# Normalising the tokens with channels on partitions, with the attention's exponentials, weighted sums and denominators rearranged

## What was changed

- On POOL, early: copies of the identity with the quadrant mask beside it (`ident_sums`, 128 and 4 columns) and the mask repeated over 32 columns (`same_quad`, 128 columns). After the denominators of the mask: the mean over the channels of x plus bias (five halving additions and a scaling, in `tok_q`) and, for each group, x minus its mean in `x_ctok`.
- On DVE, behind the last products: the mean of the output weights over their output channels, and the centred weights `w_out_c`.
- On PE: `centred_input` multiplies `x_ctok` by the identity, which turns it, into the bank of the turned tokens; the first group's stands ahead of the four turns of the samples, the second's behind them. `tokens_channels_first` adds the centred output weights times `sampT`, 16 multiplications a group, with the weights as the stationary side: centred tokens come out with channels on partitions. `variance` multiplies their squares by `same_quad`. `tokens_first` is the former multiplication to tokens on partitions; it now stands ahead of each group's scores. The 11 idle multiplications are gone.
- ACT squares the turned tokens of 256 columns and takes logarithm and exponential over 256 columns; DVE multiplies from PSUM straight into `lnT` (`normalise`). DVE's `tokens` and `centre` come behind `normalise`.
- `scores`: both halves of an image after one another, a semaphore step after every second image; in the second group the last two images wait for DVE's `tokens`, whose banks they overwrite. The exponentials are of 2, 2 and 4 images.
- Values: PE turns `lnT` back (`values_back`), DVE adds one from PSUM; POOL's addition goes.
- `weighted(0)`, `weighted(1)`, `att_to_tokens(0)`, `att_to_tokens(1)` in this order. `att_to_tokens` multiplies by `ident_sums`: 128 turned columns, and 4 more with the sums over each image's 32 channels. DVE's `tensor_reduce` in `attended` goes; the reciprocal is of these sums.
- Banks of several steps change. POOL's count of `late_ready` grows by one.

```diff
 WARM = {"start": 5, "group sums": 5, "squares": 4, "normalised": 1, "hats": 22, "layer norm": 5,
-        "projection weights": 1, "token norm": 11}
+        "projection weights": 1}
...
         SAMPLED, SPARE = 6, 7
-        CONV_OUT, PV = 3, 4
+        SAMP_T = (7, 1, 2, 3)
+        TOK_T, VAR_T = (5, 0), (4, 1)
+        CONV_OUT, PV = 2, 6
         SCORE = (4, 5, 6, 7, 0, 1, 2, 3)
-        SAMP_T = (7, 0, 1, 2)
-        EXPERT = (7, 6, 3, 1, 0, 6, 3, 2)
+        ATT_OUT = (0, 1)
+        LN_BACK = (4, 5)
+        EXPERT = (5, 3, 4, 1, 0, 3, 4, 2)
         EXPERT_ORDER = (0, 1, 2, 3, 4, 7, 5, 6)
-        GATE_T = 7
+        GATE_T = 5
         ACT_GATED = (3, 7)
...
             g.tensor_tensor(xt, xt, bcast(b_out_all[:, :], 1, NT), ALU.add).then_inc(x_tok_ready, 1)
+            g.tensor_scalar(ident_sums[:, 0:P], ident, 1.0, None, ALU.mult)
+            g.tensor_scalar(ident_sums[:, P:P + GI], quad_mask[:, :], 1.0, None, ALU.mult)
+            g.tensor_scalar(same_quad[:, :, :], bcast(quad_mask[:, :], 2, C), 1.0, None, ALU.mult).then_inc(late_ready, 1)
...
+            g.wait_ge(x_tok_ready, 1)
+            then(g.tensor_tensor(tok_q[:, :, 0:C // 2], xt[:, :, 0:C // 2], xt[:, :, C // 2:C], ALU.add))
+            for n in (8, 4, 2, 1):
+                then(g.tensor_tensor(tok_q[:, :, 0:n], tok_q[:, :, 0:n], tok_q[:, :, n:2 * n], ALU.add))
+            then(g.tensor_scalar(tok_q[:, :, 0:1], tok_q[:, :, 0:1], 1.0 / C, None, ALU.mult))
             for ga in range(GA):
                 t = slice(ga * GT, (ga + 1) * GT)
-                g.wait_ge(tok_normed, ga + 1)
-                g.tensor_scalar(tok_q[:, t, :], tok_ln[:, t, :], 1.0, None, ALU.add).then_inc(values_ready, 1)
-                g.tensor_scalar(tok[:, t, :], tok[:, t, :], -1.0, None, ALU.add).then_inc(values_ready, 1)
+                g.tensor_tensor(x_ctok[:, t, :].rearrange("p (h n) c -> p n h c", h=HALVES), x_tok[:, ga, :, :, :],
+                                tok_q[:, t, 0:1].to_broadcast([P, GT, C]).rearrange("p (n h) c -> p n h c", h=HALVES),
+                                ALU.subtract).then_inc(x_ctok_ready, 1)
+            for ga in range(GA):
+                t = slice(ga * GT, (ga + 1) * GT)
+                g.wait_ge(tok_centred, ga + 1)
+                g.tensor_scalar(tok[:, t, :], tok[:, t, :], -1.0, None, ALU.add).then_inc(tok_less_ready, 1)
             for ga in range(GA):
...
                 g.wait_ge(att_ready, ga + 1)
-                g.wait_ge(values_ready, 2 * ga + 2)
+                g.wait_ge(tok_less_ready, ga + 1)
                 g.tensor_tensor(tok2[:, t, :], att[:, t, :], tok[:, t, :], ALU.add).then_inc(tok2_ready, 1)
...
             add_taps(4)
+            def centred_input(ga):
+                for h in range(HALVES):
+                    i = ga * GT + h * GI
+                    pe.matmul(pbank(TOK_T[ga], P, h * P), x_ctok[:, i:i + GI, :], ident,
+                              start=(h == 0), stop=False, skip_group_check=True)
+            def tokens_channels_first(ga):
+                for h in range(HALVES):
+                    for side in range(2):
+                        for q in range(GI):
+                            ins = pe.matmul(pbank(TOK_T[ga], 64, h * P + side * 64)[q * C:(q + 1) * C, :],
+                                            w_out_c[:, 2 * side + h, :], sampT[:, ga * GI + q, :, :], start=False,
+                                            stop=(h == HALVES - 1 and side == 1), skip_group_check=True)
+                ins.then_inc(tokT_done, 1)
+            def variance(ga):
+                pe.wait_ge(late_ready, 1)
+                pe.wait_ge(sqT_ready, ga + 1)
+                pe.matmul(pbank(VAR_T[ga], HALVES * P), same_quad[:, :, :], sqT[:, ga, :], start=True, stop=True).then_inc(varT_done, 1)
             pe.wait_ge(x_proj_ready, 1)
+            pe.wait_ge(x_ctok_ready, GA)
+            centred_input(0)
             for b in range(4):
...
                              ident).then_inc(samp_T, 1)
-            pe.wait_ge(late_ready, 1)
+            centred_input(1)
+            pe.wait_ge(w_out_c_ready, 1)
             pe.wait_ge(sampT_ready, 2)
             pe.wait_ge(sampT_copied, 2)
-            for ga in range(GA):
+            tokens_channels_first(0)
+            tokens_channels_first(1)
+            variance(0)
+            variance(1)
+            def tokens_first(ga):
                 for side in range(2):
...
                 ins.then_inc(conv_out, 1)
-            keep_warm(7, WARM["token norm"])
...
                 pe.wait_ge(lnT_ready, ga + 1)
-                for h in range(HALVES):
-                    for q in range(GI):
+                for q in range(GI):
+                    if SCORE[ga * GI + q] >= CONV_OUT and ga == 1:
+                        pe.wait_ge(tok_ready, SCORE[ga * GI + q] - CONV_OUT + 1)
+                    for h in range(HALVES):
                         ins = pe.matmul(pbank(SCORE[ga * GI + q], 2 * P, h * 2 * P), lnT[q * C:(q + 1) * C, ga, h, :],
                                         lnT[q * C:(q + 1) * C, ga, :, :], start=True, stop=True)
-                ins.then_inc(scores_done, 1)
+                    if q % 2 == 1:
+                        ins.then_inc(scores_done, 1)
+            def values_back():
+                pe.wait_ge(exp_done, 1)
+                for ga in range(GA):
+                    for h in range(HALVES):
+                        ins = pe.transpose(pbank(LN_BACK[ga], P, h * P), lnT[:, ga, h, :], ident)
+                    ins.then_inc(ln_back, 1)
...
-                pe.wait_ge(exp_done, ga + 1)
-                pe.wait_ge(values_ready, 2 * ga + 1)
+                pe.wait_ge(exp_done, 2 + ga)
+                pe.wait_ge(values_ready, ga + 1)
                 for h in range(HALVES):
...
-                pe.wait_ge(attT_ready, ga + 1)
+                pe.wait_ge(first_attT_ready if ga == 0 else attT_ready, 1)
                 for h in range(HALVES):
-                    ins = pe.transpose(pbank(PV + ga, P, (HALVES + h) * P), attT[:, ga, h * P:(h + 1) * P], ident)
+                    ins = pe.matmul(pbank(ATT_OUT[ga], P + GI, h * (P + GI)), attT[:, ga, h * P:(h + 1) * P], ident_sums[:, :],
+                                    start=True, stop=True)
                 ins.then_inc(att_done, 1)
...
-            for ga in range(GA):
-                pe.wait_ge(tok_normed, ga + 1)
-                channels_first(2 - ga, tok_ln, ga).then_inc(lnT_done, 1)
-                scores(ga)
+            tokens_first(0)
+            scores(0)
+            tokens_first(1)
+            scores(1)
+            values_back()
             weighted(0)
+            weighted(1)
             att_to_tokens(0)
-            weighted(1)
+            att_to_tokens(1)
             pe.wait_ge(tok2_centred, 1)
             channels_first(2, tok_c, 0).then_inc(ln2T_done, 1)
-            att_to_tokens(1)
-            pe.wait_ge(late_ready, 4)
+            pe.wait_ge(late_ready, 5)
             router(0)
...
+            def squares_channels_first(ga):
+                act.wait_ge(tokT_done, ga + 1)
+                act.activation(sqT[:, ga, :], pbank(TOK_T[ga], HALVES * P), ACT.Square).then_inc(sqT_ready, 1)
+            def deviation_channels_first(ga):
+                act.wait_ge(varT_done, ga + 1)
+                inv_sqrt(rT[:, ga, :], rT[:, ga, :], pbank(VAR_T[ga], HALVES * P), eps[:, 0:1], 1.0 / C).then_inc(rT_ready, 1)
             def squares(ga, centred, squared):
...
-            def exp_scores(ga):
-                act.wait_ge(scores_done, ga + 1)
-                b = SCORE[ga * GI]
-                act.activation(probs[:, ga * GI:(ga + 1) * GI, :, :].rearrange("p n h s -> p (n h s)"),
-                               ps[:, b:b + GI, :].rearrange("p b j -> p (b j)"), ACT.Exp, bias=neg_bound[:, :]).then_inc(exp_done, 1)
+            def exp_scores(n0, n1):
+                act.wait_ge(scores_done, n1 // 2)
+                b = SCORE[n0]
+                act.activation(probs[:, n0:n1, :, :].rearrange("p n h s -> p (n h s)"),
+                               ps[:, b:b + n1 - n0, :].rearrange("p b j -> p (b j)"), ACT.Exp, bias=neg_bound[:, :]).then_inc(exp_done, 1)
...
             for ga in range(GA):
-                squares(ga, tok_centred, tok_squared)
-                deviation(ga, tok_summed, ga + 1, tok_rstd_ready)
+                squares_channels_first(ga)
             for ga in range(GA):
-                exp_scores(ga)
+                deviation_channels_first(ga)
+            exp_scores(0, 2)
+            exp_scores(2, 4)
+            exp_scores(4, 8)
             keep_attT()
...
             v.reciprocal(rden[:, :], den[:, :]).then_inc(rden_ready, 1)
+            v.wait_ge(late_ready, 2)
+            then(v.tensor_reduce(w_mean[:, :], w_out_bd[:, :, :], AX, ALU.add))
+            v.scalar_tensor_tensor(out=w_out_c[:, :, :], in0=bcast(w_mean[:, :], 2, C), scalar=-1.0 / C, in1=w_out_bd[:, :, :],
```

(51 more changed lines are left out.)

27 lines of the change are left out of this document (16 added, 11 removed).

## What the kernel has to compute

```python
x = x + conv(group_norm(x))            # ... sampled @ w_out + b_out
t = x.reshape(8, 256, 32)
n = layer_norm(t)                      # over the 32 channels
t = t + softmax(n @ n.T) @ n           # in each image, 256 x 256 scores
t = t + moe(layer_norm(t))             # 8 experts of 32 x 32, the best two by the router
```

## Where the time went without the edit

| | us |
|---|---|
| median of 3 runs | 88.15 |
| lowest, highest run | 88.05, 88.54 |
| the profiled execution | 88.16 |
| its span | 86.0 |
| PE busy, DVE busy | 73.1, 57.8 |
| ACT busy, POOL busy | 35.3, 49.0 |
| granted clock of PE, mean | 0.907 |

### Its profile

The page is one execution under the profiler, slowest core; times in us unless marked ns, Lnnn a source line. Parts: engine busy times, 40 slices in busy tenths (PEclk is TensorE's granted clock), DMA queues, the critical chain, the costliest instruction groups (busy, mean ns, idle before and its releaser), DMA issues.

```text
span 86.0 us, 1544 instructions
## 1 busy us (share of the span) xinstructions
PE 73.1 (85%) x569; PEld 60.6 (71%) x569; DVE 57.8 (67%) x111; ACT 35.3 (41%) x90; POOL 49.0 (57%) x79
## 2 busy tenths in 40 slices
PE   1999999899999998997999986987775499869930
PEld 1989598789999967997999975964432286456400
DVE  1156302518995999999989926784147969999930
ACT  0461203895785449600000003144966521099800
POOL 5109999985796999999995000019304400147910
PEclk9999999999999999999999999999999975555555
DMA  0311441028800000000000000000000000000023
GB/s 0 125 36 26 112 65 14 9 65 248 238 1 0 4 8 0 0 4 0 0 0 11 0 0 0 0 0 0 8 0 0 0 0 0 0 0 0 0 52 70
DMA packets 5256, 2.35 MB, mean 27 GB/s; under 512 B 4432, under 2 KB 4785, under 8 KB 5249
## 3 DMA queue, kind: packets, MB, share of 16 engines
q1 hardware_dynamic: 4545, 2.00, 9.8%
q10 hardware_dynamic: 704, 0.26, 1.2%
HBM read 0.81 MB, written 0.26 MB: 13 GB/s over the span
## 4 chain that ended last, share of the span: by engine, by line
DVE 30%; PE 27%; ACT 4%; issue 4%; DVEq 0%
PE ps L624 10%; DVE prod L300 6%; DVE image_all L1007 6%; PE ps L611 4%; PE ps L738 3%; PE ps L725 3%; ACT image_all L881 2%; DVE tok_v L1126 2%; ACT tok_q L870 1%; PE ps L678 1%; PE ps L767 1%; PE ps L688 1%; PE ps L661 1%; DVE prod L1167 1%; DVE tok_c L1121 1%
## 5 line engine op out<-in xcount | busy, mean ns | idle before, releaser
L523 PE MATMUL ps<-wide_ident 128*128 128x128 f32 x108 | 15.1, 295 | 1.8 <-POOL wide_ident L383 1.8
L523 PEld LDWEIGHTS ps<-wide_ident 128*128 128x128 f32 x108 | 13.7, 204 | 2.8 <-POOL wide_ident L383 1.8
L1007 DVE TENSOR_TENSOR image_all<-ps,images 128x896 f32<-128x896 f32 (+4 forms) x8 | 13.2, 1689 | 0.4 <-PE ps L611 0.4
L624 PE MATMUL ps<-wide_ident,image_all 128*128 128x128 f32 (+2 forms) x100 | 11.7, 274 | 0.9 <-DVE image_all L1007 0.9
L624 PEld LDWEIGHTS ps<-wide_ident,image_all 128*128 128x128 f32 (+2 forms) x100 | 10.9, 139 | 1.2 <-DVE image_all L1007 1.2
L611 PE MATMUL ps<-wide_ident,prod 128*128 128x128 f32 x81 | 9.9, 275 | 0.2
L611 PEld LDWEIGHTS ps<-wide_ident,prod 128*128 128x128 f32 x81 | 8.8, 141 | 0.8 <-DVE prod L300 0.7
L296 POOL TENSOR_TENSOR my<-prob,hat 128x384 f32<-128x384 f32 x8 | 7.9, 1009 | 0.7 <-DVE ps L296 0.7
L300 POOL TENSOR_TENSOR prod<-my,hat 128x1152 f32<-128x1152 f32 x3 | 7.9, 2649 | 0.2
L500 POOL TENSOR_SCALAR tok_q<-tok_ln 128x256 f32<-128x256 f32 x2 | 1.7, 850 | 11.2 <-DVE tok_ln L1130 11.2
L300 DVE TENSOR_TENSOR prod<-ps,hat 128x1152 f32<-128x1152 f32 x6 | 7.9, 1350 | 0.1
(11 more groups left out here) (179 smaller groups left out, 134.6 us busy)
## 6 DMA issues: line engine op xcount, KB each, us to landing
images<-images SPq DMA_DIRECT2D x2, 300.0 KB, 4.1
images<-images SPq DMA_DIRECT2D x2, 280.0 KB, 3.5
x_tok<-in_x SPq DMA_DIRECT2D x4, 64.0 KB, 2.4
x_rows<-in_x SPq DMA_DIRECT2D x1, 128.0 KB, 2.8
x_rows<-in_x ACTq DMA_DIRECT2D x1, 128.0 KB, 3.1
expert<-in_expert_w SPq DMA_DIRECT2D x4, 32.0 KB
out_dram<-prod SPq DMA_DIRECT2D x2, 64.0 KB, 2.3
out_dram<-prod ACTq DMA_DIRECT2D x2, 64.0 KB, 2.5
```

The costliest lines, as they stand in the source:

```text
L523: pe.matmul(pbank(bank, P), ident, ident, start=True, stop=True)
L624: ins = pe.matmul(ps[0:last, SAMPLED, c * NJ:(c + 1) * NJ], taps[:, ty % SLOTS, tx, c, 0:last], ident, start=(ty == 0 and tx == 0 and c == 0),
L1007: v.tensor_tensor(taps[:, ty % SLOTS, t0:t1, :, y0 * NI:y1 * NI], bcast(coef_rows(ty, t0, t1).rearrange("p (t j) -> p t j", j=P)[:, :, y0 ...
```

## A guess before measuring

No engine always busy: a relay of waits from sampled values to second centred tokens sets the time. The norm's 2.1 us is lost to the queue, the row sums leave 0.65: 88.15 - 0.65 = 87.5 us, range 86.8 to 88.5.

## Measured

The kernel now needs 1.2% less time.

| | before | changed |
|---|---|---|
| median of 20 runs | 88.53 us | 87.84 us |
| lowest, highest | 88.05, 89.68 | 86.85, 88.30 |
| profiled execution, its span | 88.16, 86.0 | 87.82, 86.1 |
| ratio to before, 95% interval | | 0.988 (0.985 to 0.991) |

The account below looks back on a forecast made before the run.

Parts of the forecast that it names:

- Cover of the added work: Before the sampled values are turned: POOL's, DVE's and PE's added work fits in idle time, costing nothing, at most 0.4 us.
- Tokens with channels on partitions: PE's first group after the sample turns: 0.06 us a round, 0.65 us with tail, done at 53.80 us.
- L572's pace: Rival on PE's channels-first tokens: 0.1 us a round also at 64 columns, +0.65 us, 88.1 us, no change; chance 0.18.
- L661's without overlap: Rival on the same tokens: small multiplications cost 0.047 us each, 3.0 instead of 1.0 us, 89.5 us, slower; chance 0.04.
- The floor that the Trainium skill gives: PE's channels-first tokens: some 62 ns per multiplication would make 64 records 4.0 us and the kernel 90.5 us; forecast disagreed.
- Variance to lnT: First group's variance, deviation and normalising: lnT at 56.46 us against 58.57 before, 2.1 us won.
- Scores side by side: PE's scores: all four images finish together, 1.22 us from 56.50 us; exponentials from 57.72 us, splitting wins nothing.
- The wait on tok_ready: Second group's last scores wait for DVE's tokens until 59.04 us; last exponential from 60.3 to 62.30 us.
- The queue: weighted(1) ahead of att_to_tokens(0) makes attention wait for the last exponential; DVE goes on at 64.12 us, 0.17 later.
- Denominators: DVE's row sums go, 0.46 and 0.36 us: second centred tokens at 67.28 us, 0.65 us sooner.
- signs of being wrong: Scores of images 0-1 half a microsecond early, sample turns past 51.8 us, clock under 1.00 before 66 us, changed stage behind 68 us.
- The rival that made the changed kernel slower: PE's clock falls to 1.2 GHz by 62 us, doubling later PE work: +2.2 us, 89.7 us; chance 0.11.

Follow-up runs that it names:

- a_one_exp: Changed kernel with exponentials of 4 and 4 images in place of 2, 2 and 4: first division to second centred tokens 15.87 us, ratio to before 0.991.
- b_order: Kernel before with weighted(1) ahead of att_to_tokens(0), and att_to_tokens(1) ahead of the second norm's turn: first division to second centred tokens 18.03 us, ratio 1.015.
- b_sums: Kernel before with only the denominators taken from PE's multiplication by ident_sums: first division to second centred tokens 16.39 us against 16.61, ratio 0.995.
- a_reduce: Changed kernel with DVE's row sums back and the attention turned by transposes: first division to second centred tokens 16.50 us, ratio to before 1.003.
- a_norm_only: Changed kernel with old queue, exponentials of 4 and 4 images, transposes and DVE's row sums, keeping the norm: stretch to second centred tokens 16.03 us, ratio 0.998.
- b_same: Kernel before run once more with no change, for one trace: 89.28 us at mean clock 0.892, gates 7.61 us against 7.09.
- a_values: Changed kernel with values turned back earlier, tokens_first ahead of scores, old queue, exponentials of 4 and 4 images: median 86.38 us, ratio to before 0.977.

## Review

### Why the prediction was right, and where not

The direction and the range were right, and the time of 87.5 us is 0.3 us under the measured median. It started from 88.15 us, the median of 3 runs of before; over 20 runs that median is 88.53. The gain was forecast at 0.65 us; the runs give 1.0, of which 0.74 are in the stretch that the sum described. By its steps, with the changed kernel's starts and ends less the 0.31 us by which it came late to 51.62 us:

- *Cover of the added work:* right. POOL's early copies used 1.21 of its 1.46 us of idle (forecast about 1), its differences were through at 50.43 us (forecast 50.5 to 51.3), PE's first centred input ran from 51.10 us, and the samples' turns began 0.35 us after the first division in place of 0.44.
- *Tokens with channels on partitions:* 64 records in 1.10 us, start to end. L572's pace of 0.1 us a round would have been 1.8, L661's without overlap 3.0; the forecast's 0.06 a round holds, ACT's square starts at 53.85 (forecast 53.80). The floor that the Trainium skill gives in "TensorE: Matmul & The Clock Gate", "Back-to-back issue gap", does not show: 64 records in 1.10 us are 17 ns each, under the 62 ns that it names without decoding in hardware and under the 25 ns that it names otherwise.
- *Variance to lnT:* the first group's lnT is done at 56.53 us (forecast 56.46). The logarithm took 0.47 us.
- *Scores side by side:* right. The first group's exponentials begin at 57.79 us (forecast 57.72), back to back. PE's 16 records took 1.17 us in the new order, 1.15 in the old, and the first exponential began 1.20 us after them. a_one_exp shows that the split is worth nothing.
- *The wait on tok_ready:* the second group's scores took 1.71 us in place of 1.15, and the last exponential began at 60.34 us (forecast 60.3).
- *The queue:* right. att_to_tokens(0) follows weighted(1); DVE goes on at 64.11 us (forecast 64.12), 0.16 later than before. b_order shows the same mechanism alone, at 1.42 us.
- *Denominators:* second centred tokens at 67.17 us (forecast 67.28). The **term mis-sized** is this one, by 0.1 us. The row sum of the second group was put at 0.36 us, the time from the end of the sum of squares to the reciprocal. It runs from 66.36 us, ahead of that end, and without it the reciprocal starts there (rows of before, then of the changed kernel, below): 0.44 us. It was also taken to be the same in any queue, and b_sums shows that it is not.

```profile
66.02 0.42 DVE L1126 TENSOR_REDUCE tok_v<-tok_q 128x8 f32<-128x256 f32 x1 [0.48 <-ACT tok_q L870]
...
66.36 0.41 DVE L1165 TENSOR_REDUCE att_d<-ps 128x8 f32<-128x256 f32 x1
```

```profile
66.03 0.42 DVE L1207 TENSOR_REDUCE tok_v<-tok_q 128x8 f32<-128x256 f32 x1 [0.48 <-ACT tok_q L945]
...
66.37 0.20 DVE L1246 RECIPROCAL att_r<-ps 128x8 f32<-128x8 f32 x1
```

One of its own signs of being wrong did appear: a stage behind 68 us changed its length, the one up to the gates, by 0.53 us. What the sum left out is not on this path. First, the time outside the span: the 20 runs of the changed kernel have 1.7 to 1.8 us there, the runs of before 2.1 to 2.2, the kernels with DVE's row sums (a_reduce, a_norm_only) 2.04 to 2.16, b_sums 1.94 to 2.06. So some 0.35 us of the 1.0 come from outside the span, and go with the denominators' form; 0.74 + 0.35 is 1.1, and the clock takes some of that back. Why a kernel without these instructions has less there, no run here shows; it stays open. Second, the clock. The rival that made the changed kernel slower was priced at a fall by 62 us; it fell at 67 us in the shown trace, where the forecast put the cost at 0.5 us, and it cost 0.53. But the kernel before has it too (b_same), so the rival's error was to treat the trace shown as the only course that the clock takes. These two were nowhere in the sum and have opposite signs, 0.35 us won and 0.53 lost in the runs where the clock falls early, so the nearness of 87.5 to 87.84 us is in part luck. The mechanism and the stretch are not: there the forecast is off by 0.1 us.

### What to carry to other kernels

Follow the path through the whole relay before giving a shortened stage a value: two microseconds were won at lnT and all of them were gone three steps later, because the values and the way back stood behind other work in PE's queue; moving these, and leaving the norm as it was, gave a stretch 2.0 us shorter than before. A saving's worth depends on the queue around it (0.22 us in the one, 0.63 in the other), so parts are to be measured in the kernel that will keep them. Where two spans don't differ, compare from a common point to a common point before believing it.

### What was not expected of the hardware

- The first division came at 51.31 to 52.29 us in fourteen traces, and the difference was there before the input projection at 14 us. It goes with the time until which idle multiplications take 0.42 us: until 5.1 us at most, 51.31 to 51.50 us (six traces); until 5.7 to 6.3 us, 51.62 to 51.70 (six); until 6.9 us, 51.95; until 7.3 us, 52.29. That it is the rise of the clock is read from these lengths; within a group something else moves it by up to 0.2 us, which stays open.
- The clock's fall costs only where PE is on the path: 0.5 us if it is at half before the second turn, 0.27 if only the second router is hit (a_one_exp, a_values: gates 7.37 and 7.36 us, with the turn at 0.44), nothing if it falls later (b_order, within the router: gates 7.11).
- Five to seven idle multiplications in waits went with a mean clock of 0.933 or more in every one of 22 runs, and cost the stretch nothing in three pairs of traces (15.87 and 15.87, 16.61 and 16.61, 14.62 and 14.62 us).
- The time outside the span differs between kernels by 0.35 us; the cause is open.
